# Two turns of keys moved into the last down product of a feed-forward, and their copy behind the first exponentials

### Which function is being tuned?

```python
h = shift_token(x)
q, k, v = jnp.split(h @ wqkv, 3, axis=-1)          # per head of 64
q = l2norm(q) * qs
k = l2norm(k) * ksc
q, k = rotary_xpos(q, k)
o = local_attention(q, k, v)                        # softmax(8 q k^T, band) v
x = x + o @ wo
h = layernorm(shift_token(x)) * lg + lb
a, g = jnp.split(h @ w1 + b1, 2, axis=-1)
x = x + (a * gelu(g)) @ w2 + b2
```

### What does the change do?

`down` takes a function that it calls after 12 of its 17 matmuls. The transposes of the second window's keys (`turn(it + 1, 1, 1)`), which stood between the scores of the first window and `down(1, 1)`, are called there. On ScalarE, the copy of these transposes, which stood ahead of the exponentials of unit 3, follows them.

```diff
             def feed_forward(it, more):
-                def down(c, m):
+                def down(c, m, between=None):
 ...
                     for n, (j, w, h) in enumerate(steps):
                         if n == (HT - 2) * len(PARTS):
+                            if between:
+                                between()
                             pe.wait_ge(hidden_split.sem, hidden_split.of(it, (c + 1) * HT - 2))
 ...
+                def second_keys():
+                    turn(it + 1, 1, 1)
 ...
                 if more:
                     turn(it + 1, 1, 0)
                     scores(it + 1, 1)
-                    turn(it + 1, 1, 1)
-                down(1, 1)
+                down(1, 1, second_keys if more else None)
                 if more:
                     for part in range(2):
                         project(it + 1, AHEAD, part)
 ...
             def first_exponentials(it):
                 for u in range(EARLY):
-                    if u >= 2:
-                        copy_turned(it, 1, u - 2)
+                    if u == 2:
+                        copy_turned(it, 1, 0)
                     exponentials(it, u)
+                copy_turned(it, 1, 1)
```

### Where does the old version spend its time?

The page is one execution under the profiler, slowest core; times in us unless marked ns, Lnnn a source line. Parts: engine busy times, 40 slices in busy tenths (PEclk is TensorE's granted clock), DMA queues, the critical chain, the costliest instruction groups (busy, mean ns, idle before and its releaser), DMA issues.

```text
span 2144.4 us, 36267 instructions
## 1 busy us (share of the span) xinstructions
PE 1963.3 (92%) x12064; PEld 1252.6 (58%) x12064; DVE 1466.7 (68%) x3928; ACT 1260.7 (59%) x3013; POOL 756.9 (35%) x632
## 2 busy tenths in 40 slices
PE   7978999999897779999999999988999999999999
PEld 4522333333233556777676676676777777767767
DVE  7787888888862557568568567556757856856855
ACT  4525666666664347647547646645754764755663
POOL 1033221221312466056146136335505604613620
PEclk9968999999999889999999999999999999999999
DMA  6667435436224620000000000023001000000000
GB/s 183 164 117 150 60 47 70 64 43 110 38 92 122 208 84 1 21 20 1 21 15 6 21 11 11 1 81 113 2 20 40 1 21 20 21 21 20 21 2 30
DMA packets 105447, 112.29 MB, mean 52 GB/s; under 512 B 49800, under 2 KB 84272, under 8 KB 104240
## 3 DMA queue, kind: packets, MB, share of 16 engines
q1 hardware_dynamic: 104688, 101.06, 20.9%
q0 software_dynamic: 576, 8.91, 1.1%
HBM read 67.21 MB, written 42.47 MB: 51 GB/s over the span
## 4 chain that ended last, share of the span: by engine, by line
PE 46%; DVE 6%; ACT 6%; issue 4%; POOL 3%; DVEq 0%; ACTq 0%; POOLq 0%
PE qkv_ps L1383 11%; PE s_ps L1429 5%; PE pt_ps L1500 5%; PE s_ps L1487 4%; PE o_ps L1525 4%; PE qkv_ps L1445 3%; POOL inv_norm L1855 2%; PE pt_ps L1487 2%; PE o_ps L1487 2%; PE s_ps L1445 2%; ACT x_all L1700 2%; PE pt_ps L1573 2%; PE o_ps L1573 2%; PE turn_ps L1409 1%; PE turn_ps L1509 1%
## 5 line engine op out<-in xcount | busy, mean ns | idle before, releaser
L690 ACT ACTIVATE probs<-st_ps 128x512 f32<-128x512 f32 (+3 forms) x768 | 329.9, 495 | 168.7 <-PE st_ps L595 168.3
L1383 PE MATMUL qkv_ps<-w_qkv,x_parts 128*128 128x512 f32 x1152 | 316.4, 420 | 32.3 <-DVE x_all L1950 23.1
L580 PE MATMUL s_ps<-k_stack,q_stack 96*128 96x512 bf16 (+3 forms) x768 | 243.1, 348 | 36.4 <-DVE piece_negmax L735 25.6
L1383 PEld LDWEIGHTS qkv_ps<-w_qkv,x_parts 128*128 128x128 f32 x1152 | 218.2, 198 | 85.9 <-issue 30.9
L735 DVE CUSTOM_DVE_ANT_0 att_in<-s_ps,causal 128x128 f32<-128x128 f32 (+3 forms) x512 | 233.8, 484 | 44.8 <-PE s_ps L580 44.6
L595 PE MATMUL st_ps<-q_stack,k_stack 98*128 98x512 bf16 (+3 forms) x768 | 242.0, 336 | 14.1 <-ACT probs L690 10.1
L1973 DVE CUSTOM_DVE_ANT_0 x_all<-s_ps,band 128x256 f32<-128x256 f32 (+1 forms) x512 | 178.6, 403 | 111.5 <-PE s_ps L1429 110.8
L1700 ACT ACTIVATE x_all<-x_all,negmax 128x256 f32<-128x256 f32 (+1 forms) x512 | 249.4, 491 | 5.5 <-DVE negmax L1973 5.1
L1722 ACT COPY att_in<-pt_ps 128x512 f32<-128x512 f32 (+1 forms) x256 | 143.0, 559 | 153.6 <-PE pt_ps L1500 152.2
L817 POOL TENSOR_SCALAR_AFFINE_SELECT probs<-probs 128x512 f32<-128x512 f32 x128 | 81.2, 634 | 417.9 <-ACT probs L690 417.9
L1863 POOL TENSOR_TENSOR x_all<-x_all,turn_by 128x512 f32<-128x512 f32 x128 | 180.0, 1426 | 98.4 <-PE turn_ps L1409 56.4
(11 more groups left out here) (152 smaller groups left out, 3464.3 us busy)
## 6 DMA issues: line engine op xcount, KB each, us to landing
qk_scratch<-parts SPq DMA_DIRECT2D x64, 192.0 KB, 2.8
q_stack<-qk_scratch SPq DMA_DIRECT2D x96, 128.0 KB, 6.5
k_stack<-qk_scratch SPq DMA_DIRECT2D x96, 128.0 KB, 7.0
w_ffn<-ffn_weights POOLq DMA_DIRECT2D x4, 2176.0 KB, 11.5
x_in<-xt_scratch SPq DMA_DIRECT2D x16, 512.0 KB, 4.1
ffn_weights<-w_high SPq DMA_DIRECT2D x2, 2176.0 KB, 7.6
ffn_weights<-w_raw SPq DMA_DIRECT2D x2, 2176.0 KB, 13.2
att_scratch<-att SPq DMA_DIRECT2D x32, 128.0 KB, 2.0
```

The source lines that it names most:

```text
L580: pe.matmul(s_ps[i % 3][:, 0:kw], q_stack[0:STK, slot, h, qt * P:(qt + 1) * P], k_stack[0:STK, slot, h, k0:k0 + kw], start=True, stop=True ...
L690: act.activation(probs[:, n % 3, h, q0:CH], st_ps[i % 3][:, q0:CH], ACT.Exp).then_inc(exp_done.sem, 1)
L1383: mm = pe.matmul(qkv_ps[:, part * CH:(part + 1) * CH], x_parts[:, w % XR, xp, k, :], w_qkv[:, wp, k, part * INNER:(part + 1) * INNER], sta ...
```

### What were the times without the change?

| | before |
|---|---|
| time, median of the runs | 2139.74 us |
| profiled execution: its time | 2146.12 us |
| profiled execution: span in the profile | 2144.4 us |
| mean granted clock of TensorE | 0.968 |
| TensorE matmuls busy | 1963.3 us, 92% of the span |
| VectorE busy | 1466.7 us, 68% |
| ScalarE busy | 1260.7 us, 59% |
| GpSimd busy | 756.9 us, 35% |

### What happened to the run time?

Run time stayed within half a per cent, down by 0.32%.

The changed kernel took 2133.75 us (median; 2132.98 to 2135.77) against 2142.21 us of the kernel before in the same comparison: a ratio of 0.9968, 95% interval [0.9958, 0.9979]; the ratios are estimated from all fast runs together, so they differ a little from the quotient of two medians (0.9961 here). Run again beside a second copy of the kernel before, it took 2136.92 us against 2141.11 us: 0.998 [0.997, 0.999]. So it is faster by 4 to 7 us, by the two ratios.

What follows compares the result with a forecast made beforehand. TensorE, 92% busy, was taken to bound these stages; 4 x 1.0 + 3 x 0.15 = 4.5 us, 4.2 us after small losses, gave 2135.5 us, with 8 in 10 between 2131.5 and 2139.5.

Steps and rivals of the forecast that it cites:

- 1.0 us at each of four hand-overs: Hand-overs into iterations 1 to 4, without a final addition: each should keep nearly 1.0 us of the removed stall.
- 0.15 us at each of the other three: Hand-overs into iterations 5 to 7: VectorE's final addition leaves 0.15 us of idling before the split, so each keeps about that.
- The stall of about 1.04 us at the second turn: TensorE's wait for the first turn's copy out of the same bank, 1.04 or 1.18 us, should go at each hand-over.
- TensorE then idles about a microsecond: Before the next turns of probabilities, TensorE should idle a microsecond for VectorE's output addition, whose start at 1127.09 stays.
- The gain survives: From projection to TensorE's 1.54 us wait for unit vectors: slacks all exceed 1.04 us, so early hand-overs keep nearly 1.0 us.
- About 1.0 us at the fourth hand-over: Last of the four hand-overs without a final addition: should keep nearly 1.0 us by the same path as the other three.
- The way to a slower kernel: GpSimd's third-window rotation waits for the second turn, about 2 us later; slipping 1 us a hand-over would give 2146.7 us.

### Why was the prediction right in its range and wrong in its path?

The forecast was 2135.5 us, 0.2% faster, from 1.0 us at each of four hand-overs between iterations and 0.15 us at each of the other three. The kernel took 2133.75 us (ratio 0.9968), and 2136.92 us (0.998) when run again. The total came out, the parts did not, and that it came out is luck: the order of work gave about 1.07 us of the 4.5 summed up, and the rest of the measured gain goes with less time at half clock, which the sum did not have.

A hand-over here is the passage from the feed-forward of one of the eight iterations to the attention of the next; the distance is that from the start of an iteration's last down product but one to the start of the next iteration's second. The split of x is VectorE's subtraction that leaves the low part of x for a projection.

- *The stall of about 1.04 us at the second turn goes, and the products behind it end that much sooner.* Right: the turns run inside the down product without a wait, and the projection ends 8.10 us after the scores begin instead of 9.14.
- *TensorE then idles about a microsecond, for VectorE's output addition.* Right: 0.96 us.
- *The gain survives through squares, split of x, sums, norm and unit vectors, since each slack on that way exceeds 1.04 us.* This step failed. VectorE's split of x reads two SBUF operands, and as long as GpSimd added the rotated third window it did not get on: released 1.0 us sooner, it took 1.57 us instead of 0.57 and ended 0.28 us after GpSimd's addition, as before. The 1.60 us of idle time in front of it in the kernel before was read as slack, but the floor was another engine's end that no semaphore names. With TensorE's clock held up by extra matmuls in both kernels, the distance between iterations was 138.76 us with and without the change at the first hand-over, and equal to 0.04 us at four others. The third, which waits for the next layer's weights, didn't shrink by 1.0 us either (147.47 and 146.87 us before, 147.12 and 146.94 after). With the split put behind the sums of squares in both kernels, it no longer stood in the way: then the change brought 0.79 and 0.75 us at the first two hand-overs.
- *About 0.15 us at each of the later three.* 0.0 us, by the same hold: with the extra matmuls in both kernels these distances agree to 0.03 us. The split ended 0.28 us after GpSimd's addition there too, before and after the change.
- *About 1.0 us at the fourth hand-over, like its neighbours.* The size held (1.07 us with the clock held), the path was another: there GpSimd itself waits for the last down product, before it issues the load of the next layer's weights and rotates, so everything behind it moved up.
- *TensorE's clock was left out of the sum.* That is where the rest lay. Around its waits of 0.77 to 2.1 us TensorE's granted clock falls to half at some hand-overs, at about 1.6 us each. At the fourth the half-clock stretch was half as long in both traces of the changed kernel (granted clock 0.76 over 7 us against 0.51 to 0.57), which makes the gain there 2.0 to 2.4 us. Over all runs of one comparison the mean granted clock was 0.9714 in the changed kernel (ten runs) and 0.9694 in the kernel before (19 runs), about 9 us less at half clock by an estimate from these.
- *The way to a slower kernel, GpSimd's rotation held by the later turn,* did not happen: the turns, 1.8 us later than before, ended 0.45 us ahead of the unit vectors for which GpSimd waits as well (1117.30 against 1117.75).

The main cause of the measured gain is the hand-over between the two layers, where a shorter TensorE list lets GpSimd issue its load and rotate 1.03 us sooner: with the move undone there alone, and kept at the other six, the kernel took 2140.54 us against 2139.78 us of the kernel before, ratio 1.0003 [0.9994, 1.0012]. Its distance accounts for 2.0 to 2.4 us of the 4 to 7 directly. The remainder goes with the time at half clock elsewhere; the mean clock shows that there is less of it, and only the traces show where (of the first, second, fifth, sixth and seventh hand-over, 3, 4 and 3 in the traces of the kernel before and of this kernel, 1 and 3 in those of the changed one). Why the move at the fourth should make stretches elsewhere rarer, and whether that move alone would give the whole gain, was not shown and stays open.

### What carries over to other kernels?

Idle time ahead of an instruction is slack only if nothing but its releaser holds it. Where a VectorE instruction with two SBUF inputs always ends a fixed moment after a GpSimd instruction, that end is the floor: put an instruction with one input there instead. And where TensorE stands in several short waits, read its granted clock behind them: matmuls that nobody reads, put into waits of 0.77 and 1.54 us, made this kernel 0.5% faster, ten times what the removed stalls gave by their order (11.4 us against 1.07).

### What did the runs show of the hardware that was not expected?

- A VectorE split of 128x256 values took 0.42 us with GpSimd done, 1.57 and 2.59 us beside additions of 2.38 and 2.35 us; the profile shows that time as busy, not as waiting. VectorE's four products with the sines took 3.62 us beside GpSimd's products, and 1.43 us at the fourth hand-over of the kernel before, where GpSimd stood idle.
- The same wait of TensorE, in the same kernel and execution, is followed by half clock at one hand-over and by full clock at the next, and costs about 1.5 us or nothing (140.32 against 138.80 us in one execution of the kernel before).
- Eight extra matmuls (3 + 5) at each hand-over shortened the kernel before from 2141.11 to 2129.71 us; the exchange of one reduction and one split, from 2139.78 to 2125.50 us.
